# A hybrid layer on 8 cores: where transposes, PSUM banks and residual loads are placed

## What was changed

Four places. In the FFN the transposes of the next tile's quantised input move from ahead of the down projection to behind its fifteenth of 22 contraction steps, and VectorE takes the hidden rows' block scales ahead of the residual of an earlier tile. In the softmax loop the query and key projection alternates between PSUM banks 6 and 7, and its rotation goes into the bank of its own projection; the first value product of each group of 16 is issued one group later, and the wait for the evacuation is split by bank. The residual tiles of the output projection are all loaded ahead of it, into the four old buffers and into tiles that are free by then (`b_xnT`, `b_wv`). In the first stage the quantised weights are transposed by TensorE into banks 4 and 5 and copied out by ScalarE instead of being transposed by DMA; for that `y` shares banks 2 and 3 with `z`.

```diff
@@ pe_ffn
-        if t + 1 < NT:
-            pe.wait_ge(S["f_xq"], t0 + t + 2)
-            pe_ffn_bank_free(pe, m, rep, t, 3)
-            for q in range(8):
-                i = pe.transpose(m.bankb(7)[:, q * 128:(q + 1) * 128], m.XQ[:, q * 128:(q + 1) * 128], eye[:])
-            i.then_inc(S["f_xTpe"], 1)
...
             for q in range(NI):
+                if q == 15 and t + 1 < NT:
+                    pe_ffn_input(pe, m, rep, t)      # the lines taken out above
...
+        elif t + 1 < NT:
+            pe_ffn_input(pe, m, rep, t)
@@ dve_ffn
+        if hid:
+            v.wait_ge(S["f_h"], 6 * (hn + 1))
+            scales(H[:], ha, hsc, hi)
         if 0 <= t - 3 < NT:
...
             resid(v, m, t - 3, 1, m.bankf(5), m.XR[:, 512:1024]).then_inc(S["f_res"], 1)
-        if hid:
-            v.wait_ge(S["f_h"], 6 * (hn + 1))
-            scales(H[:], ha, hsc, hi)
@@ pe_queries_keys
     def rotate(x):
-        pe.wait_ge(S["b_q1"], 2 * x + 1)
-        if x:
-            pe.wait_ge(S["b_qk"], 2 * x - 1)
-        pe.matmul(m.bankf(7), m.CST["rotm"][:], m.QB[x % 2][:], start=True, stop=True).then_inc(S["b_rpe"], 1)
+        pe.wait_ge(S["b_q1"], 2 * x + 2)
+        pe.matmul(m.bankf(6 + x % 2), m.CST["rotm"][:], m.QB[x % 2][:], start=True, stop=True).then_inc(S["b_rpe"], 1)
...
-        if x:
-            pe.wait_ge(S["b_q1"], 2 * x)
+        if x >= 2:
+
+            pe.wait_ge(S["b_qk"], 2 * (x - 2) + 1)
...
@@ pe_attn_b
-        if g >= 2:
-            k = g - 2
...
+        for k in () if g < 2 or g % 16 == 2 else (g - 3, g - 2) if g % 16 == 3 else (g - 2,):
+            pe_weighted_values(pe, m, k)
+def pe_weighted_values(pe, m, k):
...
+    if kt == 0 and u:
+        pe.wait_ge(S["b_pvev"], 2 * u - 1)
+    pe.matmul(m.bankf(4)[0:65, :], m.V[:, v:v + 65], m.P[k % 4][:, 0:512], start=(kt == 0), stop=(kt == 15))
+    if kt == 0 and u:
+        pe.wait_ge(S["b_pvev"], 2 * u)
+    pe.matmul(m.bankf(5), m.V[:, v + 2:v + 130], m.P[k % 4][:, 512:1024], start=(kt == 0),
+              stop=(kt == 15)).then_inc(S["b_pv"], 1)
@@ pool_attn_b
+    for n in range(NT):
+        if n < 4:
+            po.wait_ge(S["b_xn"], 13 + n)
+        elif n == 4:
+
+            po.wait_ge(S["b_qpe"], 64)
+        po.dma_start(out=m.XP[n], in_=xr[n]).then_inc(S["x_in%d" % (n % 4)], 16)
...
     for n in range(NT):
         po.wait_ge(S["b_res"], 2 * (n + 1))
-        po.dma_start(out=xr[n], in_=m.XB[n % 4][:]).then_inc(S["x_st%d" % (n % 4)], 16)
-        if n + 4 < NT:
-            po.wait_ge(S["x_st%d" % (n % 4)], XB0 + 16 * (n // 4 + 1))
-            po.wait_ge(S["b_ssq"], n + 1)
-            load_x(n + 4)
+        po.dma_start(out=xr[n], in_=m.XP[n]).then_inc(S["x_st%d" % (n % 4)], 16)
@@ sync_program, pe_attn_a, act_attn_a: quantised weights
-            for two in range(2):
-                out = m.QT[i % 2][:, 0:2 * w].rearrange("p (c q) -> p c q", q=256)
-                sp.dma_start_transpose(out=out[:, :, two * 128:two * 128 + 128],
-                                       in_=m.QOUT[i % 2][:, two * w:two * w + w]).then_inc(S["q_tr%d" % (i % 2)], 16)
+def pe_quantised(pe, m, r):
...
+    for c in range(w // 128):
+        a = two * w + c * 128
+        k = pe.transpose(hs(m.bankb(4 + two), c), m.QOUT[i % 2][:, a:a + 128], m.CST["eye128"][:])
+    k.then_inc(S["q_tr"], 1)
+def quantised_tiles(t, j):
+
+    i = {1: 2 * t + 1, 2: 2 * t + 1, 4: 2 * t + 2, 5: 2 * t + 2}.get(j, -1)
+    return [2 * i + (j in (2, 5))] if 0 <= i < NQ else []
+def act_quantised(ac, m, r):
...
+    out, bank = quantised_out(m, r)
+    ac.copy(out=out, in_=bank).then_inc(S["q_ev"], 1)
...
             next(prep, None)
+            for r in quantised_tiles(t, j):
+                pe_quantised(pe, m, r)
             if 0 <= t < NT:
                 for half in range(2):
...
-                    b = m.bankf(4 + half)
+                    b = m.bankf(2 + half)
```

More of the change, by code:

```diff
@@ L83 @@
     "a_res",
-    "q_in0", "q_in1", "q_in2", "q_t", "q_sq", "q_done", "q_tr0", "q_tr1", "q_out0", "q_out1",
+    "q_in0", "q_in1", "q_in2", "q_t", "q_sq", "q_done", "q_tr", "q_ev", "q_out0", "q_out1",
     "f_xin", "f_rin", "f_out", "f_w0", "f_w1", "f_w2", "f_w3", "f_w4", "f_w5", "f_wd0", "f_wd1",
@@ L197, in __init__ @@
             self.XB = [sbuf(st, "b_x%d" % k, [128, D], F32) for k in range(4)]
+            self.XP = [x[:] for x in self.XB]
+            for w, k in ((self.XNT, 8), (self.WV, 4)):
+                self.XP += [w[:, 2048 * j:2048 * j + 2048].bitcast(F32) for j in range(k)]
             self.XNB = [sbuf(st, "b_xn%d" % k, [128, D], BF16) for k in range(2)]
@@ L283, in sync_program @@
         if i < NQ:
-            src, w, dst = tasks[i]
             sp.wait_ge(S["q_done"], i + 1)
@@ L287, in sync_program @@
                 load(i + 3)
-            if i >= 2:
-                sp.wait_ge(S["q_out%d" % (i % 2)], 16 * (i // 2))
-            for two in range(2):
-                out = m.QT[i % 2][:, 0:2 * w].rearrange("p (c q) -> p c q", q=256)
-                sp.dma_start_transpose(out=out[:, :, two * 128:two * 128 + 128],
-                                       in_=m.QOUT[i % 2][:, two * w:two * w + w]).then_inc(S["q_tr%d" % (i % 2)], 16)
         if i:
             _, w, dst = tasks[i - 1]
-            sp.wait_ge(S["q_tr%d" % ((i - 1) % 2)], 32 * ((i - 1) // 2 + 1))
+            sp.wait_ge(S["q_ev"], 2 * i)
             sp.dma_start(out=dst, in_=m.QT[(i - 1) % 2][:, 0:2 * w].rearrange("p (c q) -> p c q", q=256)
@@ L448, in pool_attn_b @@
         load_x(n)
-    for n in range(4, NT + 4):
+    for n in range(4, NT):
         po.wait_ge(S["b_xn"], n - 3)
-        load_x(n % NT)
+        load_x(n)
+    for n in range(NT):
[4 more added lines that the diff above has]
+        po.dma_start(out=m.XP[n], in_=xr[n]).then_inc(S["x_in%d" % (n % 4)], 16)
+        if n == 3:
+            for k in range(4):
+                po.wait_ge(S["x_in%d" % k], XB0 + 16 * 5)
     for n in range(NT):
         po.wait_ge(S["b_res"], 2 * (n + 1))
-        po.dma_start(out=xr[n], in_=m.XB[n % 4][:]).then_inc(S["x_st%d" % (n % 4)], 16)
-        if n + 4 < NT:
-            po.wait_ge(S["x_st%d" % (n % 4)], XB0 + 16 * (n // 4 + 1))
-            po.wait_ge(S["b_ssq"], n + 1)
-            load_x(n + 4)
+        po.dma_start(out=xr[n], in_=m.XP[n]).then_inc(S["x_st%d" % (n % 4)], 16)
 def pool_wslot(m, r):
@@ L564, in pe_prepare_a @@
         pe.wait_ge(S["a_um"], 2 * n + half + 1)
-        pe.wait_ge(S["wt_ac"], 17) if n == 0 else pe.wait_ge(S["a_z"], 12 * n)
-        pe.matmul(m.bankf(2 + half), m.CST["neye"][:], m.CST["eye8"][:, 0:512], start=True, stop=False)
+        pe.wait_ge(S["q_ev"], 4 * n + 1 + half)
+        pe.matmul(m.bankf(4 + half), m.CST["neye"][:], m.CST["eye8"][:, 0:512], start=True, stop=False)
         for h in range(4 * half, 4 * half + 4):
-            i = pe.matmul(hs(m.bankf(2 + half), h % 4), hs(m.UM, h), eye[:], start=False, stop=(h % 4 == 3))
+            i = pe.matmul(hs(m.bankf(4 + half), h % 4), hs(m.UM, h), eye[:], start=False, stop=(h % 4 == 3))
         i.then_inc(S["a_utpe"], 1)
@@ L641, in pe_sequence_a @@
     yield
+def pe_quantised(pe, m, r):
+    S, i, two = m.S, r // 2, r % 2
+    w = m.qtasks()[i][1]
+    pe.wait_ge(S["q_done"], i + 1)
+    if r >= 2:
+        pe.wait_ge(S["q_ev"], r - 1)
+    for c in range(w // 128):
[5 more added lines that the diff above has]
+    return [2 * i + (j in (2, 5))] if 0 <= i < NQ else []
 def pe_attn_a(pe, m):
@@ L670, in pe_attn_a @@
                     pe.wait_ge(S["a_z"], k + 1)
-                    if t and j == 0:
-                        pe.wait_ge(S["a_yu"], 12 * t)
-                    b = m.bankf(4 + half)
+                    b = m.bankf(2 + half)
                     pe.matmul(b, eye[:], Y[:, half * 512:(half + 1) * 512], start=True, stop=False)
@@ L736, in pe_ffn, with pe_ffn_input @@
             i.then_inc(S["f_dn"], 1)
+        elif t + 1 < NT:
+            pe_ffn_input(pe, m, rep, t)
+def pe_ffn_input(pe, m, rep, t):
+    S, t0 = m.S, 16 * rep
+    pe.wait_ge(S["f_xq"], t0 + t + 2)
+    pe_ffn_bank_free(pe, m, rep, t, 3)
+    for q in range(8):
+        i = pe.transpose(m.bankb(7)[:, q * 128:(q + 1) * 128], m.XQ[:, q * 128:(q + 1) * 128], m.CST["eye128"][:])
+    i.then_inc(S["f_xTpe"], 1)
 def pe_ffn_bank_free(pe, m, rep, t, c):
@@ L768, in pe_queries_keys @@
         pe.wait_ge(S["b_xnT"], 4 * c + 4)
-        if x:
-            pe.wait_ge(S["b_q1"], 2 * x)
+        if x >= 2:
+            pe.wait_ge(S["b_qk"], 2 * (x - 2) + 1)
         for kc in range(8):
             a = p * 2048 + kc * 256 + which * 128
-            i = pe.matmul(m.bankf(6), m.WQK[:, a:a + 128], m.XNT[:, kc * T + c * 512:kc * T + c * 512 + 512],
+            i = pe.matmul(m.bankf(6 + x % 2), m.WQK[:, a:a + 128], m.XNT[:, kc * T + c * 512:kc * T + c * 512 + 512],
                           start=(kc == 0), stop=(kc == 7))
@@ L785, in pe_queries_keys @@
     yield
+def pe_weighted_values(pe, m, k):
+    S = m.S
+    u, kt = k // 16, k % 16
```

(36 more changed lines are left out.)

## The computation

```python
# per core: x is (2048, 1024) fp32
x = x + attn_a(layernorm(x), W_write, W_read, W_beta, decay)
x = x + ffn(layernorm(x), w_gate, w_up, w_down)
x = x + attn_b(layernorm(x), Wqkv, Wo)            # 16 heads of 64, softmax over 2048
x = x + ffn(layernorm(x), w_gate, w_up, w_down)

def fp4_quant_dequant(x):                         # blocks of 16 along the last axis
    scale = maximum(max(abs(xb)) / 6.0, 1e-12)
    return GRID[searchsorted(MID, abs(xb / scale))] * sign(xb) * scale
def fp4_linear(x, w):
    return einsum('bsk,nk->bsn', fp4_quant_dequant(x), fp4_quant_dequant(w))
def ffn(x, w_gate, w_up, w_down):                 # 1024 -> 2816 -> 1024
    h = silu(fp4_linear(x, w_gate)) * fp4_linear(x, w_up)
    return fp4_linear(h, w_down)
def attn_b(x, Wqkv, Wo):
    q, k, v = split(x @ Wqkv); q = q*cos + rotate_half(q)*sin; k = k*cos + rotate_half(k)*sin
    return softmax(q @ k.T / 8) @ v @ Wo
```

## Where the time went without the edit

| what | value |
|---|---|
| time, three runs | 2970.05, 2994.22, 3038.17 us (median 2994.22) |
| profiled execution | 2972.41 us, its span 2970.9 us on the slowest core |
| busy over the span | TensorE matmuls 77%, VectorE 62%, ScalarE 49% |
| first stage, 100 to 700 us | VectorE 87 to 93% of each 100 us, TensorE 70 to 77%, ScalarE 65 to 70%; granted clock 0.79 to 0.88 |
| first FFN, 900 to 1400 us | TensorE 404 of 500 us, VectorE 343, ScalarE 153; granted clock 0.91 |
| softmax loop, 1620 to 2100 us | TensorE 419 of 480 us, ScalarE 376, VectorE 176; granted clock 1.00 |
| output projection, 2250 to 2300 us | TensorE 37 of 50 us, VectorE 10, ScalarE 9; DMA 165 GB/s |
| second FFN, 2460 to 2860 us | TensorE 337 of 400 us, VectorE 295, ScalarE 120; granted clock 0.94 |

### Its profile

The page is one execution under the profiler, slowest core; times in us unless marked ns, Lnnn a source line. Parts: engine busy times, 40 slices in busy tenths (PEclk is TensorE's granted clock), DMA queues, the critical chain, the costliest instruction groups (busy, mean ns, idle before and its releaser), DMA issues.

```text
span 2970.9 us, 40876 instructions; the slowest of 8 cores (2942.8 to 2970.9 us)
## 1 busy us (share of the span) xinstructions
PE 2291.2 (77%) x13256; PEld 1097.3 (37%) x13256; DVE 1832.0 (62%) x1996; ACT 1449.0 (49%) x1880; POOL 79.1 (3%) x152
## 2 busy tenths in 40 slices
PE   2677777777577688888588888888897478888887
PEld 2444445455233344444242222222222134444443
DVE  4999988898265677777343333333312377777775
ACT  5566666676321333333235777777782123333322
POOL 1000000000000000000000000000001000000000
PEclk8688888888789799999799999999998789999999
DMA  6545444544549211110360000000004811111111
GB/s 136 120 111 125 129 121 107 134 104 104 171 149 107 70 43 43 43 43 29 99 200 12 16 16 12 16 12 16 15 17 153 277 56 36 43 43 43 43 36 50
DMA packets 211081, 230.12 MB, mean 77 GB/s; under 512 B 110456, under 2 KB 171256, under 8 KB 210112
## 3 DMA queue, kind: packets, MB, share of 16 engines
q1 hardware_dynamic: 196704, 172.95, 21.2%
q0 software_dynamic: 14176, 54.55, 7.7%
HBM read 171.64 MB, written 59.51 MB: 78 GB/s over the span
## 4 chain that ended last, share of the span: by engine, by line
PE 40%; DVE 28%; issue 14%; DMA 8%; ACT 5%; SPq 3%; DVEq 1%; POOLq 0%; POOL 0%; ACTq 0%
PE PS L733 11%; PE PS L773 5%; PE PS L833 4%; DVE fcol L1427 3%; PE PS L848 3%; DVE hq L1475 3%; PE PS L849 3%; DVE hid L1423 2%; PE PS L541 2%; DMA xr_scr<-b_x 2%; ACT b_p L1155 2%; PE PS L809 2%; DMA xin<-xr_scr 2%; DMA xr_scr<-xout 2%; PE PS L704 2%
## 5 line engine op out<-in xcount | busy, mean ns | idle before, releaser
L704 PE MATMUL PS<-wgate,xqT 128*128 128x512 bf16 (+1 forms) x1536 | 556.9, 370 | 64.0 <-DVE hid L1423 44.8
L1155 ACT ACTIVATE b_p<-PS 128x1024 bf16<-128x1024 f32 x512 | 511.4, 1033 | 143.7 <-PE PS L833 129.6
L705 PE MATMUL PS<-wup,xqT 128*128 128x512 bf16 (+1 forms) x1536 | 555.7, 370 | 0.0
L1088 ACT ACTIVATE silu<-PS 128x512 f32<-128x512 f32 x192 | 107.1, 559 | 539.0 <-PE PS L705 539.0
L733 PE MATMUL PS<-wdown,hqT 128*128 128x512 bf16 x1408 | 345.7, 410 | 25.0 <-ACT hqT L1098 25.0
L704 PEld LDWEIGHTS PS<-wgate,xqT 128*128 128x128 bf16 x1536 | 152.8, 100 | 234.5 <-issue 101.0
L1233 DVE SCALAR_TENSOR_TENSOR xout<-PS,xout 128x512 f32<-128x512 f32 x64 | 41.7, 689 | 299.1 <-PE PS L733 260.7
L733 PEld LDWEIGHTS PS<-wdown,hqT 128*128 128x128 bf16 x1408 | 146.9, 105 | 211.6 <-issue 73.9
L773 PE MATMUL PS<-b_xnT,b_wqk 128*128 128x512 bf16 x512 | 182.4, 390 | 52.1 <-DVE b_t L1500 51.8
L848 PE MATMUL PS<-b_p,b_v 128*65 128x512 bf16 x512 | 197.1, 385 | 33.1 <-DVE b_pv L1523 27.5
L705 PEld LDWEIGHTS PS<-wup,xqT 128*128 128x128 bf16 x1536 | 152.8, 99 | 149.0 <-issue 15.1
(11 more groups left out here) (197 smaller groups left out, 3941.2 us busy)
## 6 DMA issues: line engine op xcount, KB each, us to landing
xin<-xr_scr SPq DMA_DIRECT2D x32, 512.0 KB, 4.0
xout<-xr_scr SPq DMA_DIRECT2D x32, 512.0 KB, 3.3
b_x<-xr_scr POOLq DMA_DIRECT2D x32, 512.0 KB, 5.0
qstage<-wg SPq DMA_DIRECT2D x11, 1024.0 KB, 7.4
qstage<-wu SPq DMA_DIRECT2D x11, 1024.0 KB, 6.5
wdown<-wdT_scr SPq DMA_DIRECT2D x4, 2816.0 KB, 17.7
wgate<-wgT_scr SPq DMA_DIRECT2D x10, 1024.0 KB, 13.2
wup<-wuT_scr SPq DMA_DIRECT2D x10, 1024.0 KB, 13.9
```

The lines of the kernel that those rows point to most:

```text
L704: pe.matmul(g, xT[:, kc * 128:(kc + 1) * 128], m.WG[:, a:a + cols], start=(kc == 0), stop=(kc == 7))
L705: i = pe.matmul(u, xT[:, kc * 128:(kc + 1) * 128], m.WU[:, a:a + cols], start=(kc == 0), stop=(kc == 7))
L1088: ac.activation(out=m.SIL[k % 2][:, 0:cols], in_=m.bankf(2 * (k % 2), cols), func=AF.Silu).then_inc(S["f_silu"], 1)
L1155: ac.activation(out=m.P[g % 4][:], in_=m.pairf(2 * (g % 2)), func=AF.Exp, scale=0.125).then_inc(S["b_exp"], 1)
```

## A guess before measuring

Each of four stages had another bound, with TensorE binding the FFN round at about 31.9 us. Terms 148 + 8 + 50 + 31 - 20 = 217 us off gave 2755 to 2777 us; forecast 2765 us, range 2705 to 2845.

## On the chip

New time over old: 0.9049, so faster.

The changed kernel takes 2703.53 us (median of 4 runs) against 2993.58 us of the kernel before; the ratio is 0.9049, with a 95% interval of 0.9011 to 0.9086. Runs in which the cores of a die were granted a lower clock throughout, such as the one of 2974.86 us among these four (0.81 instead of 0.92), are left out of every ratio here. The profiled execution has a span of 2698.6 us, 272.3 us less than before.

A forecast was written before the change was run, and what follows sets the result against it.

The forecast's parts named there:

- the two largest terms: FFN: 148 us from TensorE's wait for xq; softmax attention: 50 us from TensorE's waits for rotary product and evacuation.
- undersized term: Both FFNs: 26 rounds x 5.7 us of TensorE's wait for xq taken off, 148 of 207 us.
- the order of VectorE: FFN tails: scales ahead of the residual give some 4 us at each tail, 8 us in all.
- Softmax loop: Softmax attention: TensorE waits 52.1 us for rotary product, 33.1 us for evacuation; 50 of 85 us counted as gain.
- Output projection: Output projection: a tile per 6.1 us, its 16 matmuls about 3.5 us; 12 tiles x 2.6 = 31 us gained.
- First stage: Added copies and transposes: 69 us on each engine, at worst 137 us in series; 20 us lost.
- The feared other side: First stage pays 137 us, FFN clock 0.83, FFN saves only 37 us: about 3010 us; chance of slower 0.02.

## Looking back

### Why the prediction was right, and what it undersized

The forecast was 2765 us with a range of 2705 to 2845 us. The measured 2703.53 us, down from 2993.58, lies just below that range's lower end: the direction and the mechanisms held, and the two largest terms were too small.

The main cause of the outcome is the place of the FFN's input transposes. With them put back ahead of the down projection, and all else as changed, the kernel takes 2876.16 us instead of 2703.53, and the two FFNs together 174 us more, out of the 188 us that the FFNs gained.

**FFN: right mechanism, undersized term.** The prediction took TensorE's wait of 5.70 us for the next tile's quantised input (xq) off a round of 37.55 us, counted on xq being there when TensorE reaches the transposes, and had TensorE bind at about 31.9 us. xq was there 2.2 us ahead of its use; the round became 30.19 us, with TensorE busy for 363 of 363 us. The mis-sized term is the wait, which was priced at its own length only. Behind the wait the granted clock stood at 0.50 of full speed, 1.2 GHz, before it came back, so the eight transposes took 1.01 us instead of 0.61 and the down projection 10.72 us instead of 9.66. With the wait filled by 24 matmuls whose results nobody reads, in the kernel before, these became 0.61 and 9.66 us, the clock stayed at 1.00, and the round fell by 1.42 us to 36.13. The wait and this loss together, 5.70 + 1.42 us, are 7.1 of the 7.36 us. The Trainium skill, on the page "TensorE: Matmul & The Clock Gate", section "HAM oscillation — how this bites in real kernels", describes a loop whose waits throttle the clock so that every iteration starts at the lower level; this trace agrees, with 0.50 in the first 2 us behind each of ten waits in a row in the first FFN. In the trace of the kernel before, eight transposes of the input took 1.01 us and eight of the hidden rows 0.61 us, which would have pointed to the missing part.

**FFN: the order of VectorE.** The prediction gave the hidden rows' scales ahead of the residual 8 us at the two tails. With that order alone put back, the FFNs took 10 and 11 us more on the slowest core (medians of the cores: 13 and 6); the steady round itself stayed at 30.27 us. The order alone, with the transposes at their old place, shortened the wait to 4.49 us but left the round at 37.52 us, since the clock then stayed low for longer.

**Softmax loop: right mechanism, discounted too far.** The prediction saw 85 us of TensorE's waits for the rotary product and the evacuation and counted 50 of them, because ScalarE's exponential was said to be close behind. The loop lost 63 us. TensorE's busy time in it stayed at 561 us, its idle time fell from 77 to 15 us, and the loop fell from 638 to 575 us: TensorE binds it, ScalarE has 508 us of work in the same 575, and what was taken off TensorE's idle time came off the time. Which of the two edits brings it is not a sum. Without the second projection bank the loop took 644 us, without the later value products 600 us; on top of the old single bank the later products bring nothing, because the wait for the rotary product grows by 12 us, about as much as the others shrink. Most of the 15 us that remain is one stall of 9.3 us behind the early residual loads, a side effect that the prediction did not have.

**Output projection: about right.** 31 us were forecast, 29 came: the tiles passed at 3.65 us each instead of 6.1, with no store in the chain of waits. Only the trace shows this; it was not undone by itself.

**First stage: right sign, smaller size.** 20 us of loss were forecast and 12 measured. With the weights transposed by DMA again the stage ends 15 us earlier, so that part of the change is a loss by itself: VectorE, busy for about nine tenths of the stage, waits longer for the value projection (22.1 instead of 14.1 us between 300 and 700 us).

**The feared other side did not come.** The strongest way to no gain was a first stage that loses 137 us, and a lower granted clock in the FFN under a TensorE that is always busy, 0.83 instead of 0.94. The stage lost 12 us, and over the steady rounds the clock rose to 1.00: in the round of the first FFN that was read before, it was below 1.00 only around and behind the wait, and with the wait filled it stayed at 1.00.

The sum was 217 us and the spans differ by 272: the FFNs gave 32 us more than forecast, the softmax loop 13, the stretch ahead of that loop 4 that were not forecast, the first stage lost 8 less, and the output projection gave 2 less.

### What to carry to other kernels

When two in-order engines wait for each other in a loop, move the consumer's step behind independent work of its own, far enough that the producer has surely finished; here 30 matmuls of 6.5 us were enough for a wait of 5.7 us. Price a TensorE wait by its length plus what the matmuls behind it lose at the lower clock, which shows when the same instruction has two durations in one trace. Before discounting a wait because another engine is close behind, compare the busy sums in that stretch: here TensorE's 561 us stood against ScalarE's 508, and nearly all that came off TensorE's idle time came off the loop. A load that is moved early into another stage can delay a small one there that the engines wait for: look at what runs beside it.

### What the hardware showed that was not expected

A shorter wait can cost as much as a longer one: behind 5.70 us of waiting the granted clock read 0.50 and then 0.76 in two stretches of 2 us, behind 4.49 us it read 0.50, 0.50 and 0.61 in three, and the round was 37.52 us against 37.55. Extra work made a program's stretch faster: 24 matmuls of no use in each FFN round took 1.42 us off it. With all eight cores running, TensorE was busy for 363 us on end at a granted clock of 1.00 in the profiled execution. And with twelve residual loads under way a small load that takes 3.0 us in the median took 8.66 us, and TensorE stood still for 9.3 us behind it.
